# Attention and expert block on one core: when the weights-times-values products of a head group run

## The diff under test

Key block 0 stays at chunk 7. The products of key blocks 1, 2 and 3 run together at chunk 2 of the next group, right before the guard's transpose, which is unchanged.

```diff
                 if c % 2 == 0 and n + LEAD < GROUPS:
                     score_unit(n + LEAD, c // 2)
-                if c == 1 and 0 < n <= GROUPS:
-                    weigh(n - 1, 2)
-                if c == 3 and 0 < n <= GROUPS:
-                    weigh(n - 1, 3)
+                if c == 2 and 0 < n <= GROUPS:
+                    for sb_ in range(1, TB):
+                        weigh(n - 1, sb_)
                 if c == 7 and n < GROUPS:
                     weigh(n, 0)
-                if c == 11 and n < GROUPS:
-                    weigh(n, 1)
                 if c == 2 and n + 1 < GROUPS:
 
                     if n == 0:
```

## The computation

```python
xn = layernorm(x)                                 # x: (8, 512, 128), f32
q, k, v = split(xn @ w_attn + b_attn)             # 16 heads of 8
scores = q @ k.T / sqrt(8) + slopes[h] * pos      # causal, softmax over keys
y = (softmax(where(causal, scores, -inf)) @ v) @ w_proj + b_proj
gate, top1 = top2_gate(softmax(xn @ wr + br))     # 8 experts, each token in its first
ffn = gate * (gelu(xn @ w1[top1] + b1[top1]) @ w2[top1] + b2[top1])
out = x + y + ffn
```

## Where the time went without the edit

| | |
|---|---|
| median of 3 runs | 476.13 us (473.77 to 476.74) |
| profiled execution, its own time / its span | 475.05 / 473.4 us |
| mean granted TensorE clock | 0.91 |
| busy: PE, DVE, ACT, POOL | 396.5, 301.8, 280.8, 245.7 us |

### Its profile

The page is one execution under the profiler, slowest core; times in us unless marked ns, Lnnn a source line. Parts: engine busy times, 40 slices in busy tenths (PEclk is TensorE's granted clock), DMA queues, the critical chain, the costliest instruction groups (busy, mean ns, idle before and its releaser), DMA issues. The chain is left out here.

```text
span 473.4 us, 11202 instructions
## 1 busy us (share of the span) xinstructions
PE 396.5 (84%) x3872; PEld 232.5 (49%) x3872; DVE 301.8 (64%) x494; ACT 280.8 (59%) x692; POOL 245.7 (52%) x370
## 2 busy tenths in 40 slices
PE   3736788787989883999999899898899889899884
PEld 2435533333434431999999644344444444444322
DVE  3565489977377765255555477787778678778401
ACT  3521146466366662666666666776667657667762
POOL 6441024358578865122222358778597586653321
PEclk9775559799599997799999999999999999999987
DMA  8999013447237324122222143453353243100000
GB/s 170 260 319 275 16 52 117 135 123 208 71 127 203 118 85 107 46 67 72 67 67 67 35 96 98 125 129 98 98 137 109 81 108 80 41 9 3 24 1 24
DMA packets 45342, 48.14 MB, mean 102 GB/s; under 512 B 7394, under 2 KB 39427, under 8 KB 45171
## 3 DMA queue, kind: packets, MB, share of 16 engines
q1 hardware_dynamic: 41424, 40.41, 31.1%
q0 software_dynamic: 3296, 6.76, 4.8%
q10 hardware_dynamic: 578, 0.40, 0.3%
HBM read 25.39 MB, written 21.89 MB: 100 GB/s over the span
## 5 line engine op out<-in xcount | busy, mean ns | idle before, releaser
L570 ACT ACTIVATE probs<-ps 128x512 f32<-128x512 f32 (+2 forms) x384 | 190.5, 527 | 107.3 <-PE ps L1162 104.3
L723 DVE TENSOR_REDUCE mx<-ps 128x2 f32<-128x1024 f32 (+2 forms) x192 | 196.5, 1045 | 76.4 <-PE ps L1014 70.7
L1162 PE MATMUL ps<-stack 61*128 61x128 bf16 (+3 forms) x512 | 124.2, 311 | 21.7 <-ACT probs L570 20.6
L917 POOL TENSOR_SCALAR_AFFINE_SELECT probs<-probs 128x512 f32<-128x512 f32 x128 | 81.2, 639 | 93.5 <-ACT probs L570 91.3
L1007 PE MATMUL ps<-stack 59*128 59x256 bf16 (+3 forms) x512 | 100.7, 317 | 5.1 <-DVE mx L723 5.1
L1136 PE MATMUL ps<-probs,vt 128*18 128x512 f32 (+3 forms) x1024 | 97.4, 454 | 7.3 <-POOL probs L917 7.0
L1162 PEld LDWEIGHTS ps<-stack 61*128 61x128 bf16 x512 | 35.8, 94 | 122.6 <-ACT probs L570 81.6
L1014 PE MATMUL ps<-tri,swap_b 64*128 64x64 bf16 (+1 forms) x384 | 70.5, 205 | 0.0
L1014 PE MATMUL ps<-tri,cbf 64*128 64x64 bf16 (+1 forms) x384 | 65.0, 205 | 0.0
L899 POOL DMA_DIRECT2D ys_sorted<-yst x39 | 21.1, 542 | 62.4 <-DVE yst L775 62.0
L545 ACT ACTIVATE hid<-ps,wcur 128x128 f32<-128x128 f32 x156 | 44.8, 375 | 0.5 <-PE ps L1094 0.5
(11 more groups left out here) (119 smaller groups left out, 394.2 us busy)
## 6 DMA issues: line engine op xcount, KB each, us to landing
stack<-qk_parts SPq DMA_DIRECT2D x64, 192.0 KB, 4.3
qk_parts<-qkp SPq DMA_DIRECT2D x16, 384.0 KB
qk_parts<-qkp SPq DMA_DIRECT2D x16, 256.0 KB
wall<-L_ffn_w SPq DMA_DIRECT2D x16, 256.0 KB, 3.0
xs_sorted<-probs SPq DMA_DIRECT2D x1, 2496.0 KB, 11.4
xst<-xs_sorted SPq DMA_DIRECT2D x39, 64.0 KB, 1.8
ys_sorted<-yst POOLq DMA_DIRECT2D x39, 64.0 KB, 2.1
xt<-L_attn_x SPq DMA_DIRECT2D x8, 256.0 KB, 6.9
```

The costliest lines, as they stand in the source:

```text
L570: act.activation(p[:, e, slots[0]:slots[0] + ns], ps[:, ST_BANK[c % 2], 0:ns * w].rearrange("p (s w) -> p s w", s=ns), ACT.Exp).then_inc(e ...
L723: dve.tensor_reduce(mx[:, n % 2, :, slots[0]:slots[0] + k, tb], src, AX_X, ALU.max, negate=True).then_inc(mx_done, 1)
L917: pool.affine_select(out=p, in_=p, compare_op=ALU.is_ge, fill=0.0, base=0, pattern=[[0, G], [1, P]], channel_multiplier=-1).then_inc(p_mas ...
L1162: last = pe.matmul(ps[:, ST_BANK[c % 2], i * w:(i + 1) * w], stack[at:at + N_STACK, b % 2, 1, 2 * g + s, P * sb_:P * (sb_ + 1)], stack[at: ...
```

## Measured

Change in run time: +4.4%.

The kernel takes 498.75 us (median of 10, 493.1 to 501.83) against 476.77 us before (median of 10): ratio 1.044, interval 1.039 to 1.049, 22 us slower. Forecast were 485 us, in a range of 468 to 501: the direction held, the loss was more than twice the forecast 9 us.

A forecast was written before the change was run, and what follows sets the result against it. In the attention groups TensorE was taken to set the pace, coupled to ScalarE through two score banks. Visits -22, mask waits -8 and new waits +40 gave +10 us: 485 us, 468 to 501 at 8 in 10.

The forecast's parts named there:

- Five full-row visits to two save 0.7 us a group, 22 us in all: Attention groups: four products and the guard become two visits, 3 x 0.24 us saved a group, 22 us over 31 groups.
- the visit's edges: Switches between score matmuls and full-row work on TensorE: leaving a visit costs 0.13 us, entering 0.11.
- New waits of 1.3 to 1.6 us a group, say 1.3, 40 us: TensorE waits about 0.4 us at chunk 0, 0.5 at chunk 2, 0.5 more at chunks 5 to 7: 40 us added.
- Mask waits of 17.8 us shrink by 8 us: Products' waits for GpSimd's mask, 17.8 us in all, mostly before the experts' stage, shrink; counted as 8 us saved.
- my two terms: Per attention group: 0.7 us saved by fewer full-row visits, against 1.3 us of new waits.
- The way I gave for a faster end: Exponentials' queue absorbs the piece, ScalarE idling about 30%; visits and half the mask waits saved: about 461 us; faster 0.27.

## Looking back

### Why the direction was right and the size wrong

The main cause: TensorE and ScalarE hand each other chunks through two banks, and in the order before, the small products between the score matmuls (0.77, 0.56 and 0.35 us) kept TensorE busy while ScalarE worked. Gathered in one 1.31 us piece at chunk 2, they leave TensorE idle at chunks 0 and 2, and ScalarE then runs dry for 1.46 us in front of chunk 3 and TensorE waits again at chunk 5. TensorE's idle time rose from 16.1 to 36.1 us in the 19 groups after the experts, 14.8 us of it in waits for exponentials and 5.2 in waits for ScalarE's copy of the guard, while its busy time fell by only 5.0 us: 15.0 us of the 23.5 between the spans of the two profiles.

Moving only blocks 2 and 3 to chunk 2 took 493.6 us, 17 us over the kernel before; moving only block 1 (to chunk 1, beside block 2) took 479.3, 3 us over. The same three products one chunk earlier took 491.2 us. With exponentials over half their columns the two orders are 7 us apart in place of 22. So taking the products of blocks 2 and 3 out of their places between the scores, at chunks 1 and 3, makes most of the loss, and two thirds of the whole loss hang on the exponentials' length. The 7 us that are left with halved exponentials, beside 10.9 us more of waits for exponentials than the other order, weren't taken apart.

Point by point:

- *Five full-row visits to two save 0.7 us a group, 22 us in all* (a visit: TensorE leaves the scores, which use half of the array's rows, for work on all rows). This is the step that failed most: TensorE's busy time fell by 0.26 us a group, 8 us over 31 groups. Even that isn't sure to be the visits': with the piece one chunk earlier and two visits fewer the busy time in the 19 groups rose by 2.1 us, with block 1 moved alone and one visit fewer by 1.6. The three products did shrink, from 0.77 + 0.56 + 0.35 = 1.68 us of TensorE's time to 1.31, but that is 0.37 us, not 0.7. I had read the visit's edges from start-to-start gaps in a stretch with no waits, and took every edge for a saving. My reading, not isolated by a run: where TensorE now stands waiting for ScalarE, the array empties all the same, so an edge is traded for another. The Trainium skill, "TensorEngine Tiling (Array Packing)", section Key Properties, says that changing the tiling mode drains the array; the 0.37 us fit that, and the trace shows that avoiding drains doesn't pay by itself.
- *New waits of 1.3 to 1.6 us a group, say 1.3, 40 us.* TensorE's idle time rose by 1.05 us a group, about 33 us for 31 groups. The places were right, the sizes too large: 0.25 us on average at chunk 0 (forecast 0.4), 0.38 at chunk 2 (0.5) and 0.26 at chunk 5 (0.5 for chunks 5 to 7, of which 6 and 7 didn't change). The waits for exponentials rose by 0.78 us a group. The other 0.27 had no term in the forecast: waits for ScalarE's copy of the guard, which the piece delays. And the group with the most other TensorE work hid nothing: the second of each sequence (transposes and projection at chunks 4 to 6) lost 1.2 us, 11.3 to 12.5, where the other three lost 0.4 to 0.8; its transposes wait up to 0.7 us for that copy. The waits of transposes and projections for the copy are 8.2 us in all, 0.4 before. With the guard's transpose ahead of the products they went away, and the groups after the experts gained 3.7 us, yet the whole nothing (498.75 us): TensorE waited 7.3 us for GpSimd's guard rows in the ten groups before the experts.
- *Mask waits of 17.8 us shrink by 8 us.* TensorE's matmuls waited 7.0 us for the mask, not 17.8: that figure, given as PE's idle time, adds 10.8 us of idle time before weight loads, which overlap the matmuls. The lines of the kernel before are below. The 7.0 us became 1.2, so 5.8 came back; that the forecast was near it is luck. The ten groups before the experts lost 0.4 us in place of 10 x 0.79. Of these 7.5 us 4.2 are mask waits (5.4 to 1.2). Their busy time fell by 6.6 us, 4.0 more than 0.26 a group, while the granted clock rose from 0.91 to 0.96; that the clock gave these 4.0 us is my reading.
- *The ends, left out of the sum.* The tail lost 4.6 and the start 2.3 us. In the tail, the last two groups, the granted clock is 0.61 in place of 0.82, and the last 24 matmuls of products take 2.77 us at half clock, against 1.66 at full clock in the kernel before; the lines are below.

With the measured terms the sum is -8 - 6 + 33 + 5 + 2 = 26 us; the 4 us of the faster clock before the experts and 1.2 us lost in the experts' stretch bring it to 23, where the spans differ by 23.5. The net cost per group, 0.6 us by my two terms, was 0.79: both terms were too large, the saving by 14 us and the waits by 7.

The waits of the products for the mask in the kernel before (us in total, times, longest):

```profile
PEld ps L1136 <- POOL probs L917: 10.8, 17, 2.1
PE ps L1136 <- POOL probs L917: 7.0, 10, 2.0
```

The last products, in the kernel before and in the changed one:

```profile
462.39 1.66 PE L1136 MATMUL ps<-probs,vt 128*18 128x384 f32 x24
```

```profile
484.78 2.77 PE L1136 MATMUL ps<-probs,vt 128*18 128x384 f32 x24
```

The way I gave for a faster end, that ScalarE's slack of about 30% absorbs the piece, fails because slack is no queue: with two banks at most two chunks are in hand, 1.2 us of exponentials, and they end before chunk 3's scores arrive.

### What to carry to other kernels

Where two engines pass small buffers back and forth, the independent work between the hand-overs is a filler; before merging it to save switches, check what each slot covers, and count the idle time that its leaving opens against the switch. A saving read from start-to-start gaps can be lost where a wait follows: here three visits fewer gave 0.26 us of busy time a group and took 1.05 us of waits. If pieces must be merged, put them where the other engine still has full buffers: one chunk earlier was worth 7.6 us of 22.

### What the hardware showed beyond that

In the last two groups, which have no scores of later groups to compute, the granted clock was 0.82 before and 0.61 after. In the changed kernel TensorE waited 0.69, 0.19 and 0.52 us for exponentials between 466.9 and 469.0 us, and from 470.4 to 487.4 us the clock was at its lower level, 1.2 GHz; in the kernel before it fell in the same groups only from 450.1 to 453.5 us and, after the last products, at 467.2. Why it stayed low so much longer after the change no run shows. The piece of 24 matmuls, 1.49 us at the full 2.4 GHz, took 2.77 us at 1.2 GHz. The Trainium skill, "TensorE: Matmul & The Clock Gate", section What's actually happening, has the gated state as the default, which activity lifts; this trace agrees as far as the clock fell after waits. The tail as a whole, waits and clock together, lost 4.6 us.
